# Two-layer graph convolution: index lookups in halves, with steps made by ScalarE instead of one-hot rows made by VectorE

### What does this kernel compute?

```python
def _egnn_conv(x, src, dst, edge_attr, W_msg, W_edge, W_root, b):
    msg = x[src] @ W_msg + edge_attr @ W_edge
    agg = jax.ops.segment_max(msg, dst, num_segments=x.shape[0])
    agg = jnp.where(jnp.isneginf(agg), 0.0, agg)
    return agg + x @ W_root + b
c1 = jax.nn.leaky_relu(_egnn_conv(X, src, dst, edge_attr, W1_msg, W1_edge, W1_root, b1))
c2 = jax.nn.leaky_relu(_egnn_conv(c1, src, dst, edge_attr, W2_msg, W2_edge, W2_root, b2))
out = _layernorm(X + c2)
```

### What was edited?

The table now holds differences between neighbouring rows, and a lookup sums them with signs (ScalarE's Sign of a distance, plus and minus one) in place of one-hot rows; half the sum plus the middle value, taken as `take_index` converts it, is the looked-up position. The hot tiles are two instead of one. The lookup is split in two halves of two columns of edges each, on TensorE and on VectorE, placed between the other work of the group. The gathers of the first stage read their indices from the table `src_all`, loaded in 7 chunks, and those of the third from `pair_first`, so the small index loads a group are gone. SyncE loads the rows of a lookup six groups after the one it used to wait with, four lookups ahead, and the bars two groups later. The differences are made once, with three more matmuls, at the middle of the first stage.

```diff
...
                 sp.dma_start(src_row[m.quad][:, :], src_rows[bass.ds(m.start, GROUP)].partition_broadcast(P))\
                     .then_inc(src_row_loaded[m.quad], 16)
 
-            def hot_rows(dve, m):
-                dve.wait_ge(src_row_loaded[m.quad], (m.quad_round + 1) * 16)
-                if m.index >= 1:
-                    dve.wait_ge(picked_ready, m.index)
+            def hot_rows(act, m):
+
+                act.wait_ge(src_row_loaded[m.quad], (m.quad_round + 1) * 16)
+                if m.back(2):
+                    act.wait_ge(picked_ready, 2 * (m.index - 1))
                 for k in range(ROWS2):
-                    last = nc.vector.tensor_scalar(src_hot[:, k, :], src_row[m.quad][:, :], row_of[:, k:k + 1],
-                                                   None, ALU.is_equal)
+                    last = nc.scalar.activation(src_hot[m.pair][:, k, :], src_row[m.quad][:, :], ACT.Sign,
+                                                bias=row_of[:, k:k + 1])
                 last.then_inc(src_hot_ready, 1)
 
-            def pick_rows(pe, m):
-                pe.wait_ge(src_hot_ready, 4 + m.index + 1)
-                if m.index >= 1:
-                    pe.wait_ge(looked_up, m.index)
-                for u in range(U):
+            def pick_rows(pe, m, half):
+                if half == 0:
+                    pe.wait_ge(src_hot_ready, 4 + m.index + 1)
+                if m.back(1):
+                    pe.wait_ge(looked_up, 2 * (m.index - 1) + half + 1)
+                for u in range(2 * half, 2 * half + 2):
                     for k in range(ROWS2):
                         for part in (high, low):
-                            last = nc.tensor.matmul(picked[:, u, 0:COLS2], src_hot[:, k, u:GROUP:U],
+                            last = nc.tensor.matmul(picked[:, u, 0:COLS2], src_hot[m.pair][:, k, u:GROUP:U],
                                                     part[:, k:GROUPS:ROWS2, :], start=(k == 0 and part is high),
                                                     stop=(k == ROWS2 - 1 and part is low))
                 last.then_inc(picked_ready, 1)
 
-            def pick_columns(dve, m):
-                dve.wait_ge(picked_ready, m.index + 1)
-                for u in range(U):
+            def pick_columns(dve, m, half):
+                dve.wait_ge(picked_ready, 2 * m.index + half + 1)
+                for u in range(2 * half, 2 * half + 2):
                     last = nc.vector.scalar_tensor_tensor(
                         out=unused[:, u, :], in0=iota[:, 0:COLS2], scalar=src_col[:, bass.ds(m.index * U + u, 1)],
...
-                        if g.back(SLOTS):
-                            sp.wait_ge(gathered[g.slot], g.round * 64)
-                        sp.dma_start(index[g.slot][0:g.parts, :],
-                                     src[bass.ds(g.start, g.width)].rearrange("(p u) -> p u", u=U))\
-                            .then_inc(index_loaded[g.slot], 16)
                         if g.index == 0:
+                            load_chunk(0)
                             sp.dma_start(dst_i[:, :], dst.rearrange("(p t) -> p t", t=HT)).then_inc(dst_loaded, 16)
 
                             sp.dma_start(dst_prev[1:HP, :], dst[HT - 1:EDGES - 1].rearrange("(p t) -> p t", t=HT))\
                     def body(g):
                         if g.index >= SLOTS:
                             load(g)
-                            load_bars(g)
+                            if g.index >= SLOTS + 2:
+                                load_bars(g.back(2))
                         elif g.index == 0:
                             for j in range(SLOTS):
                                 load(Group(j))
                             sp.wait_ge(bar_stored, 16)
                             for j in range(SLOTS):
                                 load_bars(Group(j))
-                            whole = (GROUPS - 1) * GROUP
...
-                        if g.index in LOOKUP_A:
-                            load_src_row(sp, Group(LOOKUP_A[g.index] + 1))
-
-                    each_group(body, between=lambda: load_src_row(sp, Group(0)))
+                        if g.index - ROWS_AFTER in LOOKUP_A:
+                            load_src_row(sp, Group(LOOKUP_A[g.index - ROWS_AFTER] + 4))
+
+                    def first_rows():
+                        for j in range(4):
+                            load_src_row(sp, Group(j))
+
+                    each_group(body, between=first_rows)
+                    load_bars(Group(GROUPS - 2))
+                    load_bars(Group(GROUPS - 1))
+                    for j in range(GROUPS - ROWS_AFTER, GROUPS):
+                        load_src_row(sp, Group(LOOKUP_A[j] + 4))
                     sp.wait_ge(zero_stored, 64)
                     for n in range(2):
...
                                     base=0, pattern=[[-1, P]], channel_multiplier=1).then_inc(ident_ready, 1)
 
                     def body(g):
-                        pool.wait_ge(index_loaded[g.slot], (g.round + 1) * 16)
+                        if g.index % CHUNK == 0:
+                            wait_for_chunk(pool, g.index // CHUNK)
                         if g.back(SLOTS):
                             pool.wait_ge(transposed, g.index - SLOTS + 1)
                         pool.sem_inc(engine_step, 1)
                         for u in range(U):
                             p.indirect_dma_start(
                                 item[g.slot][0:g.parts, u, 0:D], None, x[:, :],
-                                bass.IndirectOffsetOnAxis(ap=index[g.slot][0:g.parts, u:u + 1], axis=0),
+                                bass.IndirectOffsetOnAxis(ap=src_all[0:g.parts, g.index * U + u:g.index * U + u + 1],
+                                                          axis=0),
                             ).then_inc(gathered[g.slot], 16)
-                        if g.index == 0:
...
                         if g.index - 1 in BATCH_AT:
                             count(Group(BATCH_AT[g.index - 1]))
                         if g.index in LOOKUP_A:
-                            pick_rows(pe, Group(LOOKUP_A[g.index]))
+                            pick_rows(pe, Group(LOOKUP_A[g.index]), 0)
                         products(g)
                         if g.back(1):
                             go_back(g.back(1))
+                        if g.index in LOOKUP_A:
+                            pick_rows(pe, Group(LOOKUP_A[g.index]), 1)
 
                     def finish_counts():
-                        pe.wait_ge(ident_ready, 2)
+                        pe.wait_ge(ident_ready, 5)
                         pe.wait_ge(made, 2)
...
+                        pe.wait_ge(lasts_ready, 1)
+                        by_group = hist[:, :].rearrange("p (g u) -> p g u", u=U)
+                        nc.tensor.matmul(hist[:, :], next_row[:, :], cum[:, :, :], start=True, stop=False)
+                        nc.tensor.matmul(by_group[:, 0:GROUPS:2, :], minus_first[:, :], cum[:, 1:GROUPS:2, :],
+                                         start=False, stop=False)
+                        nc.tensor.matmul(by_group[:, 1:GROUPS:2, :], first_row[:, :], cum[:, 0:GROUPS:2, :],
+                                         start=False, stop=True).then_inc(shifted, 1)
+                        pe.wait_ge(tables_ready, 1)
 
                     pe.wait_ge(ident_ready, 1)
...
-                        v.tensor_scalar(row_of[:, k:k + 1], none[:, :], float(k * P - EDGES), None, ALU.add)
+                        v.tensor_scalar(row_of[:, k:k + 1], none[:, :], -1.0, float(EDGES - k * P) + 0.5,
+                                        ALU.mult, ALU.add).then_inc(steps_ready, 1)
 
                     def one_hots(b):
 
...
                         if g.index in BATCH_AT:
                             one_hots(Group(BATCH_AT[g.index]))
                         if g.index in LOOKUP_A:
-                            pick_columns(dve, Group(LOOKUP_A[g.index]))
-                            hot_rows(dve, Group(LOOKUP_A[g.index] + 1))
+                            pick_columns(dve, Group(LOOKUP_A[g.index]), 0)
                         if g.on(1):
                             dve.wait_ge(bars_loaded[g.on(1).slot], (g.on(1).round + 1) * 16)
                         if g.back(2):
                             dve.wait_ge(rows_back, g.index - 1)
                         dve.wait_ge(scanned, g.index + 1)
                         running_maximum_back(g, back, messages).then_inc(scanned_back, 1)
+                        if g.index in LOOKUP_A:
+                            pick_columns(dve, Group(LOOKUP_A[g.index]), 1)
 
                     def finish_counts():
 
...
-                        v.tensor_scalar(part_a[:, :], node_last[:, 0:COLS], 8, 8, ALU.logical_shift_right,
+                        lasts = cum[:, :, :].rearrange("p g u -> p (g u)")
+                        v.tensor_scalar(lasts, lasts, float(-MIDDLE), None, ALU.add).then_inc(lasts_ready, 1)
```

(107 more changed lines are left out.)

19 lines of the change are left out of this document (10 added, 9 removed).

### What did one profiled run look like?

One profiled execution on the slowest core, in us unless ns is written; L12 is line 12 of the kernel. 1 busy time (PEld: TensorE's weight loads), 2 busy tenths in 40 slices (PEclk: granted clock), 3 DMA queues, 4 the chain that ended last, 5 costly groups with the idle time before them and its releaser, 6 DMA issues. The chain is left out here.

```text
span 1545.9 us, 22364 instructions
## 1 busy us (share of the span) xinstructions
PE 1141.0 (74%) x6090; PEld 745.0 (48%) x6090; DVE 1244.6 (81%) x3559; ACT 579.0 (37%) x1375; POOL 955.1 (62%) x996
## 2 busy tenths in 40 slices
PE   3777777757666662777777776777739888888996
PEld 2444444435454442545555554555326655555564
DVE  4799989895666663688888888888709999999999
ACT  2222222221212210222222222222228777777885
POOL 6777777774555543677777776777445555455540
PEclk9899999987888885899999999999859999999998
DMA  8565655644555543677787776777637666667662
GB/s 161 154 168 152 169 152 154 164 137 123 140 143 139 139 124 93 173 234 221 225 232 215 230 236 190 225 230 215 192 108 213 198 203 199 201 202 209 201 199 76
DMA packets 256133, 275.80 MB, mean 178 GB/s; under 512 B 123588, under 2 KB 196556, under 8 KB 256009
## 3 DMA queue, kind: packets, MB, share of 16 engines
q1 hardware_dynamic: 174638, 113.75, 25.9%
q0 software_dynamic: 38176, 77.02, 22.5%
q10 hardware_dynamic: 43194, 83.59, 14.5%
HBM read 171.29 MB, written 102.82 MB: 177 GB/s over the span
## 5 line engine op out<-in xcount | busy, mean ns | idle before, releaser
L365 POOL DMA_INDIRECT item<-in_x,index x392 | 382.3, 975 | 186.7 <-issue 112.2
L706 POOL DMA_INDIRECT item_b<-near,index_b x392 | 372.8, 951 | 163.2 <-issue 110.2
L949 POOL DMA_INDIRECT item_n<-both,node_index x196 | 193.3, 986 | 185.2 <-DMA node_index<-pair_first 120.1
L191 PE MATMUL picked<-high,src_hot 128*128 128x196 bf16 x784 | 192.4, 297 | 136.0 <-DVE src_hot L180 136.0
L210 DVE TENSOR_TENSOR_SCAN messages<-bars,messages 96x512 f32<-96x512 bf16 x98 | 125.9, 1285 | 139.0 <-issue 118.3
L191 PE MATMUL picked<-low,src_hot 128*128 128x196 bf16 x784 | 191.3, 295 | 0.0
L210 DVE TENSOR_TENSOR_SCAN messages_b<-bars,messages_b 96x512 f32<-96x512 bf16 x98 | 125.6, 1281 | 63.0 <-PE messages_b L743 63.0
L191 PEld LDWEIGHTS picked<-high,src_hot 128*128 128x128 bf16 x784 | 98.1, 125 | 157.0 <-DVE src_hot L180 152.3
L588 ACT ACTIVATE rows<-rows_t 128x384 f32<-128x384 f32 x98 | 48.1, 491 | 333.8 <-PE rows_t L405 333.8
L867 ACT ACTIVATE rows_b<-rows_tb 128x384 f32<-128x384 f32 x98 | 48.1, 490 | 280.6 <-PE rows_tb L751 277.3
L413 PE MATMUL hist<-cols_hot,rows_hot 125*128 125x392 bf16 x400 | 107.2, 397 | 56.0 <-DVE cols_hot L489 56.0
(11 more groups left out here) (124 smaller groups left out, 2171.8 us busy)
## 6 DMA issues: line engine op xcount, KB each, us to landing
both<-rows_b ACTq DMA_DIRECT2D x97, 384.0 KB, 3.7
src_side<-feat ACTq DMA_DIRECT2D x97, 256.0 KB, 2.2
feat_b<-src_side SPq DMA_DIRECT2D x97, 256.0 KB, 4.1
near<-rows ACTq DMA_DIRECT2D x97, 192.0 KB
rows_b<-near SPq DMA_DIRECT2D x97, 192.0 KB
xs<-in_x SPq DMA_DIRECT2D x97, 192.0 KB, 3.3
out<-result SPq DMA_DIRECT2D x97, 192.0 KB
src_row<-src_rows SPq DMA_DIRECT2D x98, 128.0 KB, 3.6
```

The source lines that it names most:

```text
L191: last = nc.tensor.matmul(picked[:, u, 0:COLS2], src_hot[:, k, u:GROUP:U], part[:, k:GROUPS:ROWS2, :], start=(k == 0 and part is high), st ...
L365: p.indirect_dma_start(item[g.slot][0:g.parts, u, 0:D], None, x[:, :], bass.IndirectOffsetOnAxis(ap=index[g.slot][0:g.parts, u:u + 1], axi ...
L706: nc.gpsimd.indirect_dma_start(item[g.slot][0:g.parts, u, :], None, near[:, :], bass.IndirectOffsetOnAxis(ap=index[g.slot][0:g.parts, u:u ...
L949: nc.gpsimd.indirect_dma_start(item[g.slot][0:g.parts, 2 * h:2 * h + 2, :].rearrange("p u d -> p (u d)"), None, both[:, :], bass.IndirectO ...
```

### What were the times without the change?

| | |
|---|---|
| median of three runs | 1542.07 us |
| profiled execution, time and span | 1547.65 us, 1545.9 us |
| TensorE matmul, busy | 1141.0 us (74%) |
| VectorE (DVE), busy | 1244.6 us (81%) |
| ScalarE (ACT), busy | 579.0 us (37%) |
| GpSimd (POOL), busy | 955.1 us (62%) |
| lookups in the first stage | about 342 to 598 us |
| second stage | about 602 to 1108 us |

### Did it help?

Run time went down by 6.2%.

The changed kernel took 1447.53 us, the median of four runs (1444.2 to 1450.65), against 1543.12 us of the kernel before, timed beside it: a ratio of 0.9378, 95% interval 0.9343 to 0.9413. The profiled execution took 1444.2 us, with a span of 1442.5 us. The time lay inside the range given, 18.5 us under the predicted 1466.

The account below looks back on a forecast made before the run. The prediction took GpSimd's gather pace to bound the first stage's lookup stretch after the change, as it already did the second stage, and DVE the last. Sum: 1542 - 68 (first stage) - 8 (second) = 1466 us, range 1446 to 1500.

Parts of the forecast that it names:

- GpSimd becomes the limit at 1.25 us a gather: First stage's lookup stretch: GpSimd sets the pace, 0.95 us plus 0.3 us issue a gather, 133 gathers in 166 us.
- the low clock costs another 10 us: First stage's lookup stretch: 10 us added for times when PE at the low clock needs over 5 us a group.
- 68 us of gain in the first stage: First stage's lookup stretch: 188 us in place of 256, 68 us less, all on the path.
- The 12 us: End of the first stage's lookup stretch: about 12 us until the last group is scanned.
- the second stage gives 8 us: Second stage: GpSimd already sets the pace, with only 14.9 us of waiting for PE; 8 us of gain taken.
- the index loads were part of the limit: First stage's lookup stretch: GpSimd's 49.4 us of waits for per-group index loads end, helping make GpSimd the limit.
- ScalarE has room: First stage's lookup groups: ScalarE's 1.4 us a group gains two passes, 1.2 us, making 2.6 us, far from full.
- the rival path: First-stage lookups: PE's clock stays low or falls, Sign swaps tables, delaying stage two: about 1550 us; slower given 0.03.
- the table of differences is covered: Middle of the first stage: some 4 us of added chained work, mostly covered by gathers issued ahead.
- the third stage keeps its time: Last stage: DVE sets its time, which stays; the index loads that vanish are not what it waits for.

### Why was the prediction right, and which of its terms were not?

**Main cause.** In the first stage's lookup stretch TensorE and VectorE waited for each other once a group: picks, products, forward scan, four column passes, hot rows of the next lookup, picks. At the full clock this loop took 5.8 us; the waits in it also brought TensorE's granted clock down to a mean of 0.79, and the groups to 6.9 us on average from one forward scan to the next. That the clock and the loop are both at work is shown by 12 useless matmuls put into TensorE's waits of the kernel before: the clock went to 0.98, the groups to 5.8 us, and the kernel to 1506.2 us. The change takes the hot rows out of the loop and halves what is left, so the loop falls below the 5.0 us in which GpSimd issues a group's four gathers, and the clock goes to 0.98. The first stage ended 85.2 us earlier. With both parts undone (halves joined and steps made by VectorE behind the column passes) and all else of the change kept, the kernel took 1533.3 us and the second stage began at 604.3 us, as before (602.1).

**That GpSimd becomes the limit at 1.25 us a gather, right.** The prediction put 133 x 1.25 = 166 us from 342 us on, so a last gather at 508 us; it started at 505.4, and in the lookup stretch GpSimd waited 37.2 us for its own issue and 0.3 us for anything else.

**That the low clock costs another 10 us, mis-sized.** The prediction added 12 us until the last group was scanned and 10 us for times at the low clock, and so forecast 68 us of gain in the first stage, where 85.2 were measured. The 12 us came as forecast: the first gather of the second stage followed the last of the first by 516.9 - 505.4 = 11.5 us, against 31.5 before, so the engines behind GpSimd now keep up with it. The 10 us for the low clock were not needed (0.98 was granted). They are the larger part of the miss of 17.2 us; 4.1 us more come from the end of the stretch before, taken as 598 us where the second stage began at 602.1, and 3.1 us from the last gather and the 12 us, each a little early. Nor did the prediction say how much of the old loss was the clock: the useless matmuls alone brought 40.4 of the 85.2 us.

**That the second stage gives 8 us, mis-sized.** It gave 18.2 (540.4 us before, 522.2 after; 521.9 to 525.6 us in the traces of three variants of the changed kernel that keep the halves, the steps by ScalarE, or both). The prediction took part of the 14.9 us in which GpSimd waited for TensorE from 640 to 1090 us. Over nearly the whole stage, 606 to 1100 us, the kernel before has:

```profile
POOL item_b L706 <- PE pre_b L733: 15.5, 34, 4.0
POOL item_b L706 <- ACT index_b L854: 7.6, 4, 3.4
```

These 23.1 us fell to 3.4 + 4.9 = 8.3 us, 14.8 less. The prediction's stretch was shorter, held only 1.2 us of the waits for ScalarE, and left them out of the sum. With the old order of the lookup back, 14.5 us of the 18.2 stay, and with the whole index tables alone (no small index loads, the lookup as before) only 540.4 - 536.3 = 4.1 us came. What gives the rest was not separated: the forward scan ahead of the features, the second buffer of steps, or the rows loaded four lookups ahead.

**That the index loads were part of the limit, wrong in its weight.** The prediction named the end of the waits for index loads, 49.4 us, beside the lookup's order as what frees GpSimd. They were a symptom. The whole index tables alone, with the lookup as before, gave 1538.7 us against 1542.3; the changed kernel with the loads back in the first stage took 1450.4 us, with 0.3 us of index waits. In the trace before, SyncE issues each index load right behind a lookup's row load, which it holds back until VectorE has made its hot rows. Whether the later row loads or the shorter loop ended these waits was not tested alone; the useless matmuls, with the loads in their old order, already brought them from 49.4 to 21.9 us.

**That ScalarE has room, right.** Two passes of 714 ns, 1.4 us a lookup instead of the estimated 1.2, and ScalarE was busy 88.76 of 157 us. The estimate took the 597 ns of the feature copy, which has no bias operand. The Trainium skill (ScalarE: Activation LUTs, What ACT_TABLE_LOAD costs) gives about 280 ns + 0.833 ns an element with a bias that is a pointer, by which 512 elements are an estimate of 707 ns; this trace agrees, with 714 ns. The Trainium skill (ScalarE: Activation LUTs, Rules for kernel authors) gives relu, max, min, add and mul to VectorE and not to ScalarE; for one pass of steps, a comparison and a subtraction, the trace agrees, 345 ns on VectorE against 714. Yet the kernel with the steps on VectorE was no faster, 1453.6 us: the engine with room can do the work at twice the price.

**That the rival path does not come, right.** The rival was that the clock stays low and Sign swaps ScalarE's table at each use, for 1550 us. The prediction counted one table load before; the traces before and after hold two each, of 1.28 us, so that Sign adds none, and the clock rose.

**That the table of differences is covered, right.** From the copy of the counts to the first pick it took 350.2 - 335.8 = 14.4 us against 347.9 - 338.0 = 9.9, 4.5 us more, and GpSimd waited for TensorE 0.3 us in the stretch that follows: it issued on, and TensorE caught up.

**That the third stage keeps its time, right.** 403.4 us in both, though its 120.1 us of waits for index loads are gone: 143.3 us of waits for TensorE took their place. VectorE set the pace in both, busy 374.9 of 403 us before and 373.6 of 402 us after.

### What carries over to other kernels?

When two engines hand work to and fro once per step, write down the loop with its durations and compare it with the slowest engine's own pace; the gain ends where that pace begins, and any single cut that gets below it brings nearly all of it (here the halves or the steps, each within about 6 us of both). A loop only a little below that pace is still slow to work off what had piled up ahead of it: with the halves joined, at 4.6 us a group, the second stage began 6.9 us later than in the changed kernel. An engine's wait for a small load may only be the symptom of a loop elsewhere: look at what stands ahead of the load in the queue that issues it before removing the load.

### What did the runs show that was not expected?

Matmuls whose products nobody uses made the kernel faster: 12 of them in each of 35 lookup groups, put where TensorE waited, took the kernel before from 1545.1 to 1506.2 us, with the granted clock of the stretch at 0.98 instead of 0.79 and the groups at 5.8 us on average instead of 6.9. Where the picks stood 0.16 us apart at the lower of the two levels (1.2 GHz), they stood 0.09 us apart at 2.4 GHz. The Trainium skill (TensorE: Matmul & The Clock Gate, HAM oscillation — how this bites in real kernels) describes bursts of matmuls with waits for a DMA between them, each burst starting at the low clock again. The trace before agrees in part, with waits for VectorE in place of a DMA: picks begin at the low clock in two groups of 7.2 and 7.1 us (mean clock 0.76), but a 5.8 us group at 1.00 follows them after a wait as long as theirs (2.4 to 2.5 us). So nearly half of what the change gained in the first stage, 40.4 of 85.2 us, can be had from the clock alone, on the old order of work.

Undoing two parts was far from the sum of undoing each: against the changed kernel, joined halves cost 4.5 us, the steps put back on VectorE 6.1 us (the interval of each ratio overlaps that of the changed kernel), and both 85.8 us.
